# Turning the lengths of a pair of heads with four transposes, and adding layer 0's bias row with a product of 128 rows

### What does this kernel compute?

```python
# layer 3, attention: the squared lengths of the rows of q and k
qn = (q.real ** 2 + q.imag ** 2).sum(-1).transpose(0, 2, 1)
kn = (k.real ** 2 + k.imag ** 2).sum(-1).transpose(0, 2, 1)
...
maha = jnp.maximum(qn[..., None] + (E * E)[None] * kn[:, :, None, :] - 2.0 * E[None] * s, 0.0) / V[None]
logits = coef * jnp.log1p(maha / nu) - 0.5 * DH_ * jnp.log(V)

# layer 0, feed-forward: three blocks
y = _qlora_linear(h, qweights[i0], ...)     # ... + bias
y = _layernorm(y, ln_gamma[blk], ln_beta[blk])
```

### What does the change do?

In the heads, `sums` issues four transposes of 128x128, each writing 128 columns of bank 1, where four products with four columns each stood; ScalarE then reads column 0 of each group of 32 with a stride. In layer 0 the bias row lies in partition 0 of a 128-partition tile of zeros, and the product takes 128 rows, with a stationary matrix that has ones in its first row and zeros below; GpSimd fills the two tiles at the start, and ScalarE's queue waits for GpSimd before it issues the load of the bias rows.

```diff
-        k.fb_row, k.fb_col = k.sb("fb_row", [1, 3, D]), k.sb("fb_col", [D, 6])
+        k.fb_row, k.fb_col = k.sb("fb_row", [P, 3, D]), k.sb("fb_col", [D, 6])
         k.ln_g0, k.ln_b0 = k.sb("ln_g0", [D, 3]), k.sb("ln_b0", [D, 3])
-        k.load(k.fb_row[:, :, :], io["L0_fb"].rearrange("(j two) o -> two j o", two=2)[0:1], k.A)
+        k.first_row = k.sb("first_row", [P, P])
+        k.fill(k.first_row[:, :], 0.0)
+        k.fill(k.first_row[0:1, :], 1.0)
+        k.fill(k.fb_row[:, :, :], 0.0)
+        k.A.wait_ge(k.pool.sem, k.pool.n)
+        k.load(k.fb_row[0:1, :, :], io["L0_fb"].rearrange("(j two) o -> two j o", two=2)[0:1], k.A)
...
             y = k.bank(6 + b)
-            k.mm(y, k.ones[0:1, :], k.fb_row[:, blk, :].unsqueeze(1).broadcast_to([1, 4, D]), stop=False)
+            k.mm(y, k.first_row[:, :], k.fb_row[:, blk, :].unsqueeze(1).broadcast_to([P, 4, D]), stop=False)
...
             for i in range(TPB):
-                t = k.mm(k.bank(1)[:, 4 * i:4 * i + 4], k.lengths[:, i * P:(i + 1) * P], view(k.ident[:, 0:1], [[32, 4]]))
+                t = k.tr(k.bank(1)[:, i * P:(i + 1) * P], k.lengths[:, i * P:(i + 1) * P])
             t.then_inc(*k.h_nnp.up())
...
-            A.activation(r["nn"].rearrange("p i c -> p (i c)"), k.bank(1)[:, 0:16], ACT.Identity).then_inc(*k.h_nn.up())
+            A.activation(r["nn"][:, :, :], k.bank(1).rearrange("p (i c w) -> p i c w", i=TPB, c=4)[:, :, :, 0], ACT.Identity).then_inc(*k.h_nn.up())
```

### What did one profiled run look like?

The page is one execution under the profiler, slowest core; times in us unless marked ns, Lnnn a source line. Parts: engine busy times, 40 slices in busy tenths (PEclk is TensorE's granted clock), DMA queues, the critical chain, the costliest instruction groups (busy, mean ns, idle before and its releaser), DMA issues. The chain is left out here.

```text
span 3121.7 us, 55853 instructions
## 1 busy us (share of the span) xinstructions
PE 2984.7 (96%) x19318; PEld 2263.0 (72%) x19318; DVE 2392.9 (77%) x4760; ACT 1808.4 (58%) x4118; POOL 896.0 (29%) x836
## 2 busy tenths in 40 slices
PE   7999998999999999999678999999999999999998
PEld 5777675566666677787556878888787888778787
DVE  5878776566557455466757999999999999999997
ACT  3455544645645444443654666766666766766676
POOL 2111101101101100000533444444444444444442
PEclk9999999999999899999898999999999999999999
DMA  2000001000000000000402223232232323223221
GB/s 57 2 5 21 21 14 51 1 1 1 1 1 1 1 1 1 1 1 2 113 14 48 48 55 73 58 75 58 49 75 57 73 56 75 58 48 75 48 46 44
DMA packets 79514, 111.69 MB, mean 36 GB/s; under 512 B 15941, under 2 KB 32520, under 8 KB 79240
## 3 DMA queue, kind: packets, MB, share of 16 engines
q1 hardware_dynamic: 75266, 105.77, 14.2%
q10 hardware_dynamic: 3974, 2.37, 0.3%
HBM read 34.43 MB, written 6.55 MB: 13 GB/s over the span
## 5 line engine op out<-in xcount | busy, mean ns | idle before, releaser
L3341 DVE CUSTOM_DVE_ANT_0 scratch<-scratch,tb,coef 128x512 f32<-128x512 f32 (+3 forms) x512 | 511.0, 1033 | 1.3 <-ACT scratch L3413 1.3
L75 PE MATMUL banks<-lower 128*128 128x128 f32 (+2 forms) x2688 | 507.1, 354 | 1.7 <-DMA lower<-in_L_w2T 1.1
L75 PEld LDWEIGHTS banks<-lower 128*128 128x128 f32 (+1 forms) x2688 | 342.4, 193 | 166.6 <-issue 165.4
L75 PEld LDWEIGHTS banks<-scratch,tb 128*128 128x128 f32 x2560 | 357.6, 192 | 102.5 <-issue 62.3
L75 PE MATMUL banks<-scratch 128*128 128x256 f32 (+3 forms) x1088 | 380.0, 435 | 10.9 <-ACT scratch L3021 8.9
L3506 POOL TENSOR_TENSOR normed<-normed,aT 128x512 f32<-128x512 f32 x128 | 176.8, 1381 | 705.8 <-DVE aT L3299 425.9
L75 PE MATMUL banks<-scratch,tb 128*128 128x128 f32 x2560 | 369.5, 275 | 0.0
L83 DVE SCALAR_TENSOR_TENSOR scratch<-tb,nn,banks 128x512 f32<-128x512 f32 (+3 forms) x512 | 263.6, 534 | 112.3 <-PE banks L75 112.3
L75 PEld LDWEIGHTS banks<-n,pt 128*128 128x128 f32 x2560 | 300.7, 192 | 54.9 <-ACT pt L3435 51.1
L75 PE MATMUL banks<-n,pt 128*128 128x128 f32 x2560 | 323.5, 278 | 3.1 <-ACT moe L3454 3.1
L83 DVE SCALAR_TENSOR_TENSOR scratch<-scratch,tb 128x512 f32<-128x512 f32 (+3 forms) x512 | 319.7, 654 | 2.3
(11 more groups left out here) (431 smaller groups left out, 5512.1 us busy)
## 6 DMA issues: line engine op xcount, KB each, us to landing
scratch<-normed SPq DMA_DIRECT2D x512, 128.0 KB, 2.4
tb<-head_rows SPq DMA_DIRECT2D x32, 512.0 KB, 8.9
turn<-head_turns SPq DMA_DIRECT2D x32, 128.0 KB, 3.5
xs<-in_x SPq DMA_DIRECT2D x8, 256.0 KB
head_turns<-loads SPq DMA_DIRECT2D x8, 256.0 KB, 2.5
head_turns<-rotation SPq DMA_DIRECT2D x8, 256.0 KB, 2.8
w<-in_L_Wqk SPq DMA_DIRECT2D x8, 256.0 KB, 3.1
out<-xs SPq DMA_DIRECT2D x8, 256.0 KB, 2.3
```

What stands on the lines that cost most here:

```text
L75: return self.T.matmul(out, lhsT, rhs, start=start, stop=stop, skip_group_check=True)
L3341: x = V.tensor_tensor_reduce(y, y, view(hd["tb"][:, e, 2, i * P + 127:i * P + 128], [[-1, n]]), k.coef[:, h:h + 1], 3e38, ALU.add, ALU.min ...
```

### How long did it take before?

| what | before |
|---|---|
| median of 3 runs (lowest to highest) | 3119.06 us (3116.82 to 3129.43) |
| the profiled execution, its own time | 3122.96 us |
| its span in the trace | 3121.7 us |
| TensorE matmul (PE) busy | 2984.7 us, 96% |
| TensorE weight load (PEld) busy | 2263.0 us, 72% |
| VectorE (DVE) busy | 2392.9 us, 77% |
| ScalarE (ACT) busy | 1808.4 us, 58% |
| GpSimd (POOL) busy | 896.0 us, 29% |
| mean granted clock of TensorE | 0.973 |

### What happened to the run time?

Faster: a run takes 1.3% less time than it did.

The changed kernel takes 3081.07 us (median of 4 runs, 3076.81 to 3085.15) beside 3119.66 us of the kernel before: a ratio of 0.9869, 95% interval 0.9846 to 0.9891. 38.6 us are gained, 1.2%, where 24 were forecast; the range (3085 to 3109) was missed on the fast side.

What follows compares the result with a forecast made beforehand. The prediction took TensorE to bound the heads, busy 400.00 of 400 us. It summed 3119 - 23 (heads) - 2 (layer 0) + 1 (start) to about 3095 us, 8 times in 10 between 3085 and 3109.

Steps and rivals of the forecast that it cites:

- the mechanism in the heads: Heads: TensorE is the bound, so time taken off it comes off the end, within VectorE's slack of about 7%.
- two terms of the sum: The gains forecast for the heads, 23 us, and for layer 0's bias product, perhaps 2 us.
- Layer 0: nothing lost and perhaps 2 us gained: Layer 0's bias product keeps its 512 columns: no loss, perhaps 2 us gained, mostly where such a product ran long.
- The heads: 23 us forecast: Heads: 0.39 us from each of 64 pairs, 25 us, counted as 23 us for the pipeline's filling and draining.
- The 0.39 us per pair: Heads: products of the lengths hold TensorE 0.82 us, four transposes of the same size 0.43 us; 0.39 us saved per pair.
- the filling and draining of the pipeline: Heads: some pairs there are not bound by TensorE, so 23 us are counted instead of 25.
- The slower case: Heads: transposes lower the granted clock from 1.00 to 0.97, costing 43 us, about 3137 us in all; slower: chance 0.05.
- The 1 us counted for the fills: Start: the three fills and the later load lie beside other transfers and cost at most 1 us.

### Why was the prediction wrong in size?

The direction and the mechanism in the heads were right; two terms of the sum were too small, and for the same reason: the cost was sought at the product itself and not at what stands beside it.

- **Main cause of the measured outcome.** TensorE bounds the kernel in the heads (busy 400 of 400 us) and nearly so in layer 0 (395 of 414 us), and the change takes time from it in both. With the change in the heads alone the kernel took 3092.6 us and with that in layer 0 alone 3106.7 us, beside 3120.9 us before: 28.3 and 14.2 us. The whole change took 3081.1 us beside 3119.7 (and 3076.5 beside 3117.0 on another chip): 38.6 and 40.5 us. An estimate takes from each run's time the part of its span in which the clock was not granted (one minus its mean granted clock, times the span). Then the heads give 29.0 us, layer 0 gives 5.9 us and both together 35.3 us, so the two add up; the rest is clock that was granted in addition.
- **"Layer 0: nothing lost and perhaps 2 us gained" was the step that failed.** It measured 14.2 us. The prediction took the bias product of one row to cost what its 512 columns cost, and set the lengths of its records beside the start-to-start time of others. Between products of 128 rows a product of 1, 32 or 64 rows holds TensorE 1.05 us instead of 0.86; the record ahead of it costs 0.09 us more and the group behind it 0.10 us more: 0.39 us, 24 times, 9.4 us. Net of the clock 7 to 8 us of this are seen between the first and the last bias product; where the other 2 us go is open. The slots could be read in the trace before: the bias product took 1.05 us and the group behind it, eight records of 128 columns, 1.00 to 1.09 us, while two records of 512 columns took 0.87 us in the heads and eight of 128 columns 0.89 us.
- **The rest of layer 0's gain is the clock, for which the sum had no term.** With one row, 11.9 and 15.3 us of the clock were not granted between 70 and 490 us; with 128 rows 5.1 to 8.5 us. Doubling the products of one row brought the clock of that part to 0.91 (one run), while doubling products of 128 rows left it at 0.98 (one run). With products of one row 14 of 24 falls of the clock began in such a product or the group behind it, with 128 rows none of 30. With 64 rows, one run, only 3.4 us were not granted, so the loss does not come with every product of fewer rows, and why the clock falls is open.
- **The heads: 23 us forecast, 28.3 us measured.** The 0.39 us per pair for bringing the lengths to partitions was right (0.38 measured). Missed were 0.08 us in the projection behind it, which went from 1.80 to 1.72 us, and 2 us were taken off for the filling and draining of the pipeline that were not lost. The period fell by 0.46 us, and 64 times that is 29 us.
- **Why four transposes are cheaper than four products of four columns.** Not for their columns: with the new layer 0, products with all 128 columns gave the same period as those with four, 22.74 us, and the same time (3106.7 us). A 32-bit product is two records, each with its weight load, and a transpose is one; either kind takes 0.11 us per record of 128 columns.
- **The slower case, a clock that falls because transposes replace products, did not come.** The heads stayed at 1.00 between 2000 and 2400 us.
- **The start.** The 1 us counted for the fills could not be shown; without them the first transposes started at 18.8 us, with them at 18.7.

### What carries over to other kernels?

Price an instruction of TensorE from its start to the start of the next group, and look at its neighbours on both sides too: a short product between full ones, or one with fewer rows, can charge its cost to them. Here a single row added by a product was better given 128 rows, mostly zeros, since the products around it have 128; it saved up to 0.39 us each time and some of the clock. When two versions differ by less than their scatter, compare their times net of the clock that was not granted. Products with few columns that bring numbers to partitions pay for the records, not for the columns, and a 32-bit transpose has half as many records.

### What was not expected of the hardware?

VectorE's logits instruction of 128x512 takes 0.74 us by itself and 1.53 us while GpSimd multiplies. Before the change the first of two such instructions in a pair had started ahead of GpSimd's multiplication and took 0.74 us (VectorE's and GpSimd's timelines before):

```profile
2212.40 0.74 DVE L3341 CUSTOM_DVE_ANT_0 scratch<-scratch,tb,coef 128x512 f32<-128x512 f32 x1
2212.71 2.80 POOL L3496 TENSOR_TENSOR scratch<-backwards,nn 128x512 f32<-128x512 f32 x2 [1.17 <-ACT nn L3405]
```

The changed kernel gives GpSimd its input earlier against VectorE, and both instructions run beside it (VectorE's timeline):

```profile
2212.75 1.53 DVE L3346 CUSTOM_DVE_ANT_0 scratch<-scratch,tb,coef 128x512 f32<-128x512 f32 x1
...
2214.21 1.52 DVE L3346 CUSTOM_DVE_ANT_0 scratch<-scratch,tb,coef 128x512 f32<-128x512 f32 x1
```

GpSimd's timeline there:

```profile
2212.68 2.50 POOL L3501 TENSOR_TENSOR scratch<-backwards,nn 128x512 f32<-128x512 f32 x2 [0.80 <-ACT nn L3410]
```

With GpSimd's multiplications cut to 32 columns both take 0.74 us (VectorE's timeline of that kernel):

```profile
2215.09 0.74 DVE L3346 CUSTOM_DVE_ANT_0 scratch<-scratch,tb,coef 128x512 f32<-128x512 f32 x1
...
2215.76 0.74 DVE L3346 CUSTOM_DVE_ANT_0 scratch<-scratch,tb,coef 128x512 f32<-128x512 f32 x1
```

It goes both ways: in the pairs of before, where VectorE's instruction came first, GpSimd's two multiplications took 2.80 us instead of 2.50. The Trainium skill's page SBUF — State Buffer, section SBUF: two separate sides, says that VectorE (with both inputs in SBUF) and GpSimd lock a pair of ports for a whole instruction, and that the one that comes second waits. The trace agrees that the second waits, 0.8 us for VectorE and 0.3 us for GpSimd; it doesn't show that the lock holds for a whole instruction, since half of GpSimd's 2.50 us is 1.25 us, and GpSimd's spans are rough.

This cost nothing here, since VectorE had waited for TensorE. Its waits between 2000 and 2400 us, before (waiter, releaser, us in total, times, longest):

```profile
DVE scratch L83 <- PE banks L75: 28.7, 18, 1.6
```

And after:

```profile
DVE scratch L83 <- PE banks L75: 6.2, 18, 0.3
```

Of VectorE's slack of 1.6 us per pair 0.3 is left. The shorter period has spent 0.46 us of it, and GpSimd's earlier start 0.8 us. In 400 us the latter is 14 of the 22 us by which VectorE's busy time rose; the shorter period gives the other 8.

The other thing not expected: four products into 32 partitions each, 128x512, took 1.00 us together in the changed kernel, and one of them alone took 0.97 us.
